# In odd steps of a layer-normalised recurrence, the slot's second row is made before the state's transpose

**Trace summary.** The page is one execution under the profiler, slowest core; times in us unless marked ns, Lnnn a source line. Parts: engine busy times, 40 slices in busy tenths (PEclk is TensorE's granted clock), DMA queues, the critical chain, the costliest instruction groups (busy, mean ns, idle before and its releaser), DMA issues.

```text
span 2485.8 us, 42423 instructions
## 1 busy us (share of the span) xinstructions
PE 2447.1 (98%) x10031; PEld 1310.3 (53%) x10031; DVE 2188.3 (88%) x10934; ACT 1013.3 (41%) x1859; POOL 1240.0 (50%) x2433
## 2 busy tenths in 40 slices
PE   8999999999999999999999999999999999999996
PEld 4555555555555555555555555555555555555544
DVE  6798889988889988889988889988899888899887
ACT  5444343444434444433443434443334444334310
POOL 2544555544555545555545555445555455555443
PEclk9999999999999999999999999999999999999998
DMA  3112211212211212212122112122112122121121
GB/s 113 24 50 53 60 43 41 53 49 56 60 38 45 52 48 60 52 37 54 48 52 60 43 41 55 47 56 60 43 40 52 49 58 57 35 50 49 34 60 36
DMA packets 99678, 125.14 MB, mean 50 GB/s; under 512 B 31975, under 2 KB 48743, under 8 KB 99432
## 3 DMA queue, kind: packets, MB, share of 16 engines
q1 hardware_dynamic: 98560, 121.12, 20.0%
q10 hardware_dynamic: 872, 1.31, 0.2%
HBM read 71.96 MB, written 33.55 MB: 42 GB/s over the span
## 4 chain that ended last, share of the span: by engine, by line
POOL 42%; DVE 30%; PE 15%; issue 12%; ACT 0%; DMA 0%; POOLq 0%; SPq 0%; DVEq 0%; ACTq 0%
POOL dw L429 38%; DVE wq L946 13%; DVE dw L973 8%; DVE dw L959 8%; POOL ln L456 4%; PE bank L1260 3%; PE bank L1249 3%; PE bank L1239 2%; PE bank L1327 2%; PE bank L1328 1%; PE bank L1270 1%; PE bank L1279 1%; PE bank L1288 0%; PE bank L1190 0%; PE bank L1213 0%
## 5 line engine op out<-in xcount | busy, mean ns | idle before, releaser
L429 POOL TENSOR_TENSOR dw<-q,minus_half 8x1 f32<-8x1 f32 x2048 | 1085.7, 530 | 1186.9 <-DVE wq L946 1153.7
L1327 PEld LDWEIGHTS bank<-Mscan,wT 128*65 128x65 f32 x2046 | 228.2, 136 | 617.5 <-issue 606.2
L1249 PE MATMUL bank<-xnorm,gateT 128*128 128x512 f32 x1024 | 507.8, 595 | 0.9 <-DVE sgT L899 0.9
L946 DVE SCALAR_TENSOR_TENSOR wq<-dw 8x65 f32<-8x65 f32 x2048 | 443.6, 217 | 70.2
L1260 PE MATMUL bank<-xnorm,gateT 128*128 128x512 f32 x1024 | 500.5, 595 | 0.1
L1239 PE MATMUL bank<-xnT,WT 128*128 128x512 f32 x1024 | 494.7, 593 | 0.0
L1327 PE MATMUL bank<-Mscan,wT 128*65 128x128 f32 x2046 | 404.2, 279 | 15.0 <-DVE wT L976 12.2
L1328 PE MATMUL bank<-Mscan,wT 128*65 128x128 f32 x2046 | 391.8, 273 | 0.0
L973 DVE SCALAR_TENSOR_TENSOR dw<-dw 8x64 f32<-8x64 f32 x1024 | 279.4, 273 | 110.8 <-POOL dw L429 85.9
L963 DVE SCALAR_TENSOR_TENSOR dw<-bank,dw 8x128 f32<-8x128 f32 x1024 | 343.1, 335 | 9.6 <-PE bank L1328 7.4
L959 DVE SCALAR_TENSOR_TENSOR dw<-dw 8x64 f32<-8x64 f32 x1024 | 279.6, 273 | 77.0 <-POOL dw L429 75.4
(11 more groups left out here) (188 smaller groups left out, 2740.9 us busy)
## 6 DMA issues: line engine op xcount, KB each, us to landing
xc<-in_x SPq DMA_DIRECT2D x252, 128.0 KB, 2.8
xa<-in_x SPq DMA_DIRECT2D x252, 128.0 KB, 2.7
out<-o SPq DMA_DIRECT2D x248, 128.0 KB, 2.4
dw<-dtok SPq DMA_DIRECT2D x127, 96.0 KB
wtok<-dw SPq DMA_DIRECT2D x128, 33.0 KB
gateT<-in_gateT SPq DMA_DIRECT2D x1, 2048.0 KB
WT<-in_WT SPq DMA_DIRECT2D x1, 1024.0 KB, 7.8
xa<-in_x SPq DMA_DIRECT2D x4, 256.0 KB
```

Source lines behind the costliest of these rows:

```text
L429: nc.gpsimd.tensor_tensor(dw[0:B, t, CR:CR + 1], q[:], minus_half[0:B, 0:1], ALU.pow).then_inc(s["r_ready"], 1)
L946: V.scalar_tensor_tensor(out=wq[:], in0=w_eps, scalar=1.0 / S, in1=w_eps, op0=ALU.mult, op1=ALU.mult, accum_out=q[:]).then_inc(s["q_ready" ...
L1249: ins = mm(mbank["gate", m][:], gateT[:, k, P * m:P * m + P], xnorm[p][:, k, :], start=(k == 0), stop=(k == KH - 1))
L1327: mm(scanP[0:WIDE, 0:2 * S], wT[:, 0:WIDE], Mscan[:, 0, :], start=True, stop=False)
```

**Starting point.**

| | before |
|---|---|
| time, median of 3 runs (lowest to highest) | 2488.64 us (2485.96 to 2490.5) |
| span of the profiled execution | 2485.8 us |
| busy share of the span: PE / DVE / ACT / POOL | 98% / 88% / 41% / 50% |
| chain that ended last: POOL / DVE / PE / issue | 42% / 30% / 15% / 12% |
| largest lines of that chain | POOL L429 38%, DVE L946 13%, DVE L973 8%, DVE L959 8% |
| L976 transpose: count, busy, mean | 1024, 232.9 us, 227 ns |
| L981 second row: count, busy, mean | 1024, 244.7 us, 239 ns |
| DVE idle ahead of L963, released by PE L1328 | 7.4 us |

**Task.**

```python
x_norm = _layernorm(x, ln_in_g, ln_in_b)
x_norm = x_norm + conv(x_norm, conv_w) + conv_b
gate, input_gate = split(x_norm @ gate_w.T + gate_b)
Bm = x_norm * sigmoid(input_gate) @ B_w.T + B_b
Cm = x_norm @ C_w.T + C_b
A_bar = expm(dt_A * A)

def step(state, bc):
    b_t, c_t = bc
    s = state @ A_bar + b_t
    s = _layernorm(s, ln_st_g, ln_st_b)
    return (s, c_t * s)

ys = scan(step, state0, (Bm, Cm))          # 2048 steps
s = (ys @ D_w.T + D_b) * sigmoid(gate)
g = silu(xn @ W.T + b + (xn @ V_r) @ C.T)
out = x + s * g
```

**Modification.** In an odd step VectorE makes the second row (L981, with the wait for the next slots' transfer that precedes it at every sixteenth step) directly behind the sum of squares, and transposes the state behind it. Both instructions, their operands and their semaphores stay the same.

```diff
                 square_sum(i, t)
-                V.transpose(wT[0:32, 0:S], dw[:, t, CD:CM]).then_inc(s["wT_ready"], 1)
                 if t % QT == QT - 1:
                     of, q = divmod(i * NQ + t // QT + 1, NQ)
                     if of < NC:
                         wait_for(dve, D_IN[q], 16, of, 16)
                 V.scalar_tensor_tensor(out=dw[0:B, t, CM:CM2], in0=dw[0:B, before, CM2:SLOT], scalar=r,
                                        in1=dw[0:B, t, CM:CM2], op0=ALU.mult, op1=ALU.add).then_inc(s["a_ready"], 1)
+                V.transpose(wT[0:32, 0:S], dw[:, t, CD:CM]).then_inc(s["wT_ready"], 1)
```

**After the run.** The kernel needs nearly the same time, 0.31% more.

The changed kernel takes 2497.53 us (median; 2496.21 to 2497.63) where the kernel before, on the same chip, takes 2490.07 us: ratio 1.0031, 95% interval 1.0021 to 1.0042. The forecast was 2496 us, and slower.

A forecast was written before the change was run, and what follows sets the result against it. The bound was the chain of steps, GpSimd's power and VectorE's state and squares, about 2.35 us a pair. Some 0.13 us in one pair plus about six small payments made 0.24 us an iteration, 7.5 over 31: 2496 us, range 2488 to 2511.

The forecast's parts named there:

- the swap removes nothing and only makes the transposed state later: Odd step: transpose and second row swap places, VectorE's work stays the same, wT comes one issue slot, 0.16 us, later.
- The slack: Before the even step's L963: the product may start up to 0.54 us behind the transpose's old start without holding L963.
- idle time behind that addition takes in lateness: Behind L963, in the pair of steps 47 to 49 before the change: of 0.14 us late only 0.02 was paid.
- one pair, whose product came latest already: Pair of steps 47 to 49: product about 0.79 us behind the transpose's old start, paying some 0.13 us.
- about six more pairs: Other pairs of the same iteration: product 0.13 to 0.15 us late, each paying 0.01 to 0.03 us.
- The strongest other way: TensorE catches up between late pairs, idle time behind L963 takes in all lateness: 2489 us; chance of within 0.2%: 0.34.

**Why the prediction was right.**

The change makes the kernel 0.31% slower (2490.07 to 2497.53 us) because the state's transpose comes 0.20 us later, and with it TensorE's product for the next two steps. Most pairs of steps take that in. One pair in 32 can't, the one whose product comes latest (the heavy pair below): in the traces it goes from 2.376 to 2.520 us in each iteration, which is 4.3 us over 30 iterations and half of the 0.283 us that an iteration lost. With VectorE's order untouched and only TensorE's product made to wait for the second row, the kernel took 1.0030 times the time of before and that pair 2.522 us: the lateness of the product is the main cause, not VectorE's order.

**That the swap removes nothing and only makes the transposed state later** held. The delay was taken as one issue slot, 0.16 us, and measured 0.20: behind the sum of squares the second row takes 0.269 instead of 0.239 us. The slack had been put at just the delay, so in every pair the even step's addition of the product came a little late, in most of them 1.69 instead of 1.64 us behind the odd step's state.

**That idle time behind that addition takes in lateness** held, and the runs show its size and its condition. In the heavy pair, where a piece of VectorE's other work of 0.40 us stands behind the addition, the addition came 1.914 us behind the state in the mean, 0.28 later than the 1.636 of an undisturbed pair, and the pair took 2.52 instead of 2.35 us: 0.17 paid, 0.11 free. In the pair two before it, with such a piece too, it came 0.14 late and 0.02 was paid. In one with a piece of 0.47 us it came 0.08 late and 0.02 was paid, so about 0.06 was free. Where no piece stands there, more is free: in three such pairs the addition came about 0.18 us late, and they took 0.003 to 0.006 us more than before. But that isn't without an end. The next state starts from what the addition writes, about 0.44 us behind the addition's start where nothing else holds it, and in an undisturbed pair 2.35 us behind the state before. By these figures I estimate 2.35 - 1.64 - 0.44 = 0.27 us free without a piece. It fits that the heavy pair, once its piece was moved away, brought the addition 0.28 us late and paid 0.01. In the first iteration a pair without a piece, whose addition was 0.48 us late already before the change, came 0.19 later and paid all of it.

**That one pair, whose product came latest already, would pay 0.13 us** held. By the prediction's own figures the product would be 0.25 us late (0.79 less 0.54) with 0.12 free, so 0.13 over an undisturbed pair; it measured 0.28 late, 0.11 free and 0.17 over, which is 0.144 more than before. In the kernel with the change and one half addition taken out from behind that late addition of the product, the product came just as late and the pair took 2.361 instead of 2.520 us. So in that pair lateness became time through the piece that VectorE, in order, had to make before the next state. That pair isn't the whole cost: with the half addition moved in both kernels the change still costs 4.9 us (2488.44 to 2493.33).

**The term that was mis-sized** is that of "about six more pairs", each to pay 0.01 to 0.03 us, which is some 0.11 us an iteration. Six more pairs (from steps 41, 43, 45, 51, 55 and 59) did bring the addition 0.13 to 0.19 us later than an undisturbed pair does, but four of them have no piece behind it, and the six together paid 0.04 us (one of them 0.021). Another pair paid 0.021 that came 0.08 late. Two costs had no term at all. The profiled execution after shows a thin spread: the 29 pairs other than the three named are longer by 3 ns in the mean, some 0.10 us an iteration, 2.9 us in all. In the kernel with the same order and the moved addition they are about 1 ns longer than before, so most of that spread isn't shown to come from the order, and what makes it was not tried. And the first iteration, where products are late before the change too, lost 0.95 us.

So the mechanism and the pair were forecast, but that the total came within 1.5 us is in part luck: the six pairs paid about 2 us less than forecast over the iterations, and the spread and the first iteration made up for it.

**The strongest other way**, that idle time would take in all lateness and leave 2489 us, fell with the heavy pair alone.

TensorE is why the lateness could pile up at all. The product waits in TensorE's program behind matmuls that fill a pair: in the heavy pair it started 1.28 us behind the state, 0.25 later than in a pair where it waits for the transposed state alone (1.03). The Trainium skill, "PSUM — Partial Sum Buffer", section "Engine vs sequencer instructions", says that matmuls start and complete in program order. The trace agrees as far as starts go (ends of matmuls are modelled): in both pairs the product's weights were loaded 0.11 us behind the end of the transpose, but its first matmul followed the load's start by 0.03 us in the undisturbed pair and by 0.29 in the heavy one, where two gate matmuls stand in front of it.

The busy share of TensorE was 98% in both kernels and told nothing of this. The Trainium skill, "Perfetto Trace Analysis", section "Identifying the Most-Contended Engine", says that matmul busy time is no good measure of how near a kernel is to its roofline. Here it stayed at 98% while TensorE's share of the chain that ended last went from 15% to 91% and the time moved by 0.3%.

**What to carry to other kernels.**

When a change makes a value later, first find what stands, in program order, between its consumer and the next link of the chain that sets the time. Lateness is free up to the idle time that is left there: here about 0.11 us with a filling piece of 0.40 us behind the consumer, and an estimated 0.27 with nothing behind it; what went beyond was paid in full. Then look for the stretch where the engine that makes the value is already late (that one pair, not the mean pair, carried half of an iteration's loss here). When the chain of waits changes its engine from one run to the next, read pair lengths before believing that the limit has moved.

**What was not expected of the hardware.**

Directly behind the sum of squares (whose accumulator is read out in a separate instruction of 0.07 us) an operation of 8 x 64 took 0.269 us, and behind the transpose 0.239; the piece that now stands behind the transpose took 0.37 us (372 ns at the shortest) where the same piece took 0.40 behind the second row. So with the order of two independent operations the second row became 30 ns longer and the piece behind the two some 30 ns shorter, and the second of the two operations starts 0.20 us behind the first instead of 0.16. Why is not known. The longer second row by itself isn't what cost the time: the kernel with VectorE's old order, in which only the product waits for the second row, has second rows of 0.239 us and took 1.0030 times the time of before, the changed kernel 1.0031.
